# A graph network's batch loop written out, with additive rows set between head rows

## What was changed

- The loop of seven turns is written out in the program; all waits are on constants, and the increments behind them go.
- In the loop's order the pairs of rows of ADD1 alternate with the pairs of head 1. Two pairs of ADD2 stand among the last rows of head 3. The epilogue's order stays.
- A head's results are no longer transposed back before they are scaled. The sums (features on partitions) stay as they are; the inverse sums of the exponentials are spread to 128 x 128 by VectorE, transposed by TensorE, and GpSimd multiplies both. The transposes of z (z0, z1) and ScalarE's copies of them go; the projection for GAT2 takes four steps over 64 features in place of two over 128.
- ScalarE's copy out of the sums of a pair waits, behind a head's pair, until GpSimd has finished that pair.
- The projection's low half (VectorE) is a task of its own, and the projections are at other steps: those of the next batch's head 0 are at the end of the turn, where they were at its start.

```diff
     order = [pair for u, hn in ((0, 1), (1, 2), (2, 1), (3, 2)) for pair in pairs_of(u, hn)] + [None] * GAP
     tasks = [("before", "xn", 0, c) for c in range(NC)]
-    tasks += [("before", name, 0, g) for g in range(2) for name in ("proj", "hn")]
+    tasks += [("before", name, 0, g) for g in range(2) for name in ("proj", "low", "hn")]
     for u in range(H - 1):
         for g in range(2):
-            tasks += [(NB * u + 4 + 5 * g, "proj", u + 1, g), (NB * u + 5 + 5 * g, "hn", u + 1, g)]
+            first = NB * u + 5 + 4 * g
+            tasks += [(first, "proj", u + 1, g), (first + 1, "low", u + 1, g), (first + 2, "hn", u + 1, g)]
+    tasks += next_head(NB * (H - 1))
     end = NB * H
-    tasks += [(end - 4, "z0", GAT2, 0), (end - 3, "z1", GAT2, 0), (end - 1, "z0", GAT2, 1), (end, "z1", GAT2, 1)]
-    tasks += [(end + 1, "proj", GAT2, 0), (end + 3, "z0", GAT2, 2), (end + 4, "z1", GAT2, 2), (end + 5, "hn", GAT2, 0)]
-    tasks += [(end + GAP - 1, name, GAT2, 3) for name in ("z0", "z1")]
-    tasks += [(end + GAP - 1, name, GAT2, 1) for name in ("proj", "hn")]
+    tasks += [(end, "proj", GAT2, 0), (end + 1, "low", GAT2, 0), (end + 4, "hn", GAT2, 0)]
+    tasks += [(end + GAP - 1, name, GAT2, 1) for name in ("proj", "low", "hn")]
...
+def next_head(first):
+
+    tasks = [(first + (2, 3, 4, 5.5)[c], "xn", 0, c) for c in range(NC)]
+    for g in range(2):
+        at_g = first + 7 + 4 * g
+        tasks += [(at_g, "proj", 0, g), (at_g + 1, "low", 0, g), (at_g + 2, "hn", 0, g)]
+    return tasks
+
+
 def loop_order():
 
     heads = [pair for u, hn in ((0, 1), (1, 2), (2, 1), (3, 2)) for pair in pairs_of(u, hn)]
-    return pairs_of(GAT2, 2) + heads[0:8] + pairs_of(ADD1, 0) + heads[8:32] + pairs_of(ADD2, 0)
+    first, second = pairs_of(ADD1, 0), pairs_of(ADD2, 0)
+    turns_about = [pair for both in zip(first, heads[8:16]) for pair in both]
+    return pairs_of(GAT2, 2) + heads[0:8] + turns_about + heads[16:24] + second[0:1] + heads[24:28] + second[1:2] \
+        + heads[28:32] + second[2:8]
 
 def main_loop():
...
     tasks = []
     for c in range(NC):
         n = CH * c
-        tasks += [((8, 9, 10, 11.5)[c], "xn", 0, c)]
         tasks += [(10 + n, "la", GAT2, c), (11 + n, "lb", GAT2, c), (13 + n, "lc", GAT2, c), (14 + n, "ld", GAT2, c)]
         tasks += [(15.5 + n, "xt", ADD1, c), (16 + n, "h", ADD1, c), (17 + n, "r", ADD1, c)]
         for unit in (ADD1, ADD2):
             end = at(order, unit, n + CH - 1)
             tasks += [(end + 7, "ra", unit, c), (end + 8, "rb", unit, c)]
-        xt = (53, 59, 71, 81)[c]
-        tasks += [(xt, "xt", ADD2, c), (xt + 1, "h", ADD2, c), (xt + 2, "r", ADD2, c)]
-    for unit, times in ((0, (9.5, 11, 12, 13)), (1, (22, 23, 26, 27)), (2, (51, 52, 57, 58)), (3, (69, 70, 75, 76))):
+        xt = (65.5, 67.5, 69.5, 71.5)[c]
+        tasks += [(xt, "xt", ADD2, c), (xt + 0.5, "h", ADD2, c), (xt + 1.5, "r", ADD2, c)]
+    for unit, firsts in ((1, (21, 27)), (2, (46, 54)), (3, (74, 77))):
         for g in range(2):
-            tasks += [(times[2 * g], "proj", unit, g), (times[2 * g + 1], "hn", unit, g)]
+            at_g = firsts[g]
+            tasks += [(at_g, "proj", unit, g), (at_g + 1, "low", unit, g), (at_g + 2, "hn", unit, g)]
+    tasks += next_head(80)
     last = at(order, H - 1, NB - 1)
-    tasks += [(last - 4, "z0", GAT2, 0), (last - 3, "z1", GAT2, 0), (last, "z0", GAT2, 1), (last + 1, "z1", GAT2, 1)]
-    tasks += [(last + 2, "proj", GAT2, 0), (last + 4, "z0", GAT2, 2), (last + 5, "hn", GAT2, 0)]
-    tasks += [(last + 6, "z1", GAT2, 2), (last + 8, "z0", GAT2, 3), (last + 9, "z1", GAT2, 3)]
-    tasks += [(last + 10, "proj", GAT2, 1), (last + 11, "hn", GAT2, 1)]
+    tasks += [(last + 1, "proj", GAT2, 0), (last + 2, "low", GAT2, 0), (last + 5, "hn", GAT2, 0)]
+    tasks += [(last + 9, "proj", GAT2, 1), (last + 10, "low", GAT2, 1), (last + 11, "hn", GAT2, 1)]
...
-def run_segments(eng, counts, run):
+    def __init__(self, sem):
+        self.sem, self.n = sem, 0
+
+
+def run_segments(run):
 
     run(PROLOGUE)
-    with eng.Fori(0, B - 1) as b:
-        enter_loop(counts, b)
+    for _ in range(B - 1):
         run(LOOP)
-        leave_loop(counts)
     run(EPILOGUE)
...
-def stand_alone_wait(eng, sem, value, gates):
-
-    eng.wait_ge(sem, value)
-    eng.sem_inc(gates, 1)
...
             def finish(row):
 
-                p, unit, pair = row.pair, row.unit, slice(row.t - 1, row.t + 1)
-                dst = z[:, pair, unit * D:(unit + 1) * D] if unit < H else y[:, pair, :]
+                p, unit = row.pair, row.unit
+                wait(copied_c, copied_c.n + p + 1)
+                if unit < H:
+                    dst = zt[:, unit, row.t // 2, :]
+                    nc.gpsimd.tensor_tensor(dst, ot[:], ob[:].rearrange("p r n -> p (r n)"), ALU.mult)
+                    drain_link(pool)
+                    nc.gpsimd.tensor_scalar(dst, dst, bhs[:, unit:unit + 1], None, ALU.add).then_inc(out_done, 1)
+                    return
+                dst = y[:, row.t - 1:row.t + 1, :]
                 scales = rc[:, row.place - 1:row.place + 1].unsqueeze(2).to_broadcast([P, 2, D])
-                wait(copied_c, copied_c.n + p + 1)
                 drain_link(pool)
                 wait(rc_c, rc_c.n + p + 1)
                 if not row.gat:
...
                     return
                 nc.gpsimd.tensor_tensor(dst, ob[:], scales, ALU.mult)
                 drain_link(pool)
-                bias = (bhs[:, unit, :] if unit < H else bos[:]).unsqueeze(1).to_broadcast([P, 2, D])
-                nc.gpsimd.tensor_tensor(dst, dst, bias, ALU.add).then_inc(out_done, 1)
+                nc.gpsimd.tensor_tensor(dst, dst, bos[:].unsqueeze(1).to_broadcast([P, 2, D]),
+                                        ALU.add).then_inc(out_done, 1)
...
-                elif name in ("z0", "z1"):
-                    k = int(name[1])
-                    px_free()
-                    if k == 0:
-                        z_c.n += 1 if c else (H - 1) * NC + 1
-                        wait(z_c)
-                    for q in range(CH):
-                        last = nc.tensor.transpose(px[:, q * P:(q + 1) * P],
-                                                   z[:, c * CH + q, k * P:(k + 1) * P], ident[:])
-                    last.then_inc(zt_psum, 1)
-                    px_used(zt_c)
                 elif name == "proj":
                     px_free()
-                    wait(zt_c if unit == GAT2 else xn_c)
+                    if unit == GAT2:
+                        z_c.n += 2 if c else (H - 1) * NC + 2
+                    wait(z_c if unit == GAT2 else xn_c)
+                    heads = H if unit == GAT2 else 1
                     for q in range(CH):
                         own = slice(q * P, (q + 1) * P)
-                        for k in range(2 if unit == GAT2 else 1):
+                        for u in range(heads):
                             for side in range(2):
+                                part = slice(side * D, (side + 1) * D)
                                 if unit == GAT2:
-                                    weights, moving = wo[:, k, :], zt[:, side, k, own]
+                                    weights, moving = wo[part, u, :], zt[part, u, CH * c + q, :]
                                 else:
                                     first = (2 * c + side) * BANK + q * P
                                     weights, moving = wh[:, unit, :], xt[:, first:first + P]
-                                last = nc.tensor.matmul(px[side * D:(side + 1) * D, own], weights, moving,
-                                                        start=(k == 0), stop=(k == 1 or unit != GAT2))
+                                last = nc.tensor.matmul(px[part, own], weights, moving,
+                                                        start=(u == 0), stop=(u == heads - 1))
...
             def turn_back(row):
 
-                wait(ot_c, ot_c.n + row.pair + 1)
+                if row.unit < H:
+                    wait(rc_c, rc_c.n + row.pair + 1)
+                    turned = rcw[:]
+                else:
+                    wait(ot_c, ot_c.n + row.pair + 1)
+                    turned = ot[:]
                 px_free()
-                nc.tensor.transpose(px[:, 0:P], ot[:], ident[:]).then_inc(back_ready, 1)
+                nc.tensor.transpose(px[:, 0:P], turned, ident[:]).then_inc(back_ready, 1)
                 px_used(back_c)
...
             def take_sums(row):
 
                 if row.pair or back_c.n:
-                    wait(back_c, back_c.n + row.pair)
+                    used = out_c if where[0].behind_head(row) else back_c
+                    wait(used, used.n + row.pair)
                 wait(pv_c, pv_c.n + row.pair + 1)
                 nc.scalar.copy(ot[:], po[:, 0:P]).then_inc(ot_ready, 1)
...
                 pair = slice(row.place - 1, row.place + 1)
                 wait(exp_c, exp_c.n + row.k + 1)
```

(106 more changed lines are left out.)

115 lines of the change are left out of this document (56 added, 59 removed).

## The program it belongs to

```python
x = _layernorm(x + _L0(x, W0, a0, adj))                       # gated sums over neighbours
# L1: four heads, then one more of the same kind on their results
h = jnp.einsum('bnc,hdc->bhnd', x, Wh)
out_h = softmax(where(mask, h @ h.T, NEG)) @ h + bh           # per head
z = leaky_relu(concat_heads(out_h), 0.2)                      # 2048 x 256
h2 = jnp.einsum('bnk,dk->bnd', z, Wo)
out2 = softmax(where(mask, h2 @ h2.T, NEG)) @ h2 + bo
x = _layernorm(x + (_layernorm(leaky_relu(out2, 0.2)) * gamma + beta))
# L2 and L3: additive attention, slopes 0.01 and 0.2
e = leaky_relu(left[:, :, None] + right[:, None, :])          # left, right: Xw @ a_l, Xw @ a_r
x = _layernorm(x + softmax(where(mask, e, NEG)) @ Xw)         # twice
```

## Baseline

| | |
|---|---|
| time, median of 3 runs | 5901.94 us (5892.9 to 5911.97) |
| profiled execution, its own time | 5898.7 us |
| its span | 5896.9 us |
| granted TensorE clock, mean | 0.965 |
| busy: PE, PEld, DVE | 5353.8, 4553.0, 4219.7 us |
| busy: ACT, POOL | 3775.6, 1881.5 us |
| chain that ended last | PE 72%, issue 8%, DVE 5%, ACT 4%, DVEq 4% |

### Its profile

One profiled execution on the slowest core, in us unless ns is written; L12 is line 12 of the kernel. 1 busy time (PEld: TensorE's weight loads), 2 busy tenths in 40 slices (PEclk: granted clock), 3 DMA queues, 4 the chain that ended last, 5 costly groups with the idle time before them and its releaser, 6 DMA issues.

```text
span 5896.9 us, 163797 instructions
## 1 busy us (share of the span) xinstructions
PE 5353.8 (91%) x52610; PEld 4553.0 (77%) x52610; DVE 4219.7 (72%) x7321; ACT 3775.6 (64%) x5553; POOL 1881.5 (32%) x1724
## 2 busy tenths in 40 slices
PE   8499899989999898998989899998989989899966
PEld 7388787877788787887878777886878878787755
DVE  5666577667776778667786677767787677866766
ACT  3265567566766767666676667667576675766665
POOL 4300034042510525024250434206150152503366
PEclk9699999999999999999999999999999999999988
DMA  5200000000000000000000010000000001000000
GB/s 176 58 13 9 16 13 9 9 9 20 9 9 9 11 22 5 13 9 15 18 5 13 6 24 9 9 9 10 19 9 13 6 12 24 5 13 5 13 1 5
DMA packets 124202, 97.07 MB, mean 16 GB/s; under 512 B 94432, under 2 KB 97248, under 8 KB 123360
## 3 DMA queue, kind: packets, MB, share of 16 engines
q1 hardware_dynamic: 123360, 86.24, 5.9%
HBM read 35.35 MB, written 8.91 MB: 8 GB/s over the span
## 4 chain that ended last, share of the span: by engine, by line
PE 72%; issue 8%; DVE 5%; ACT 4%; DVEq 4%; POOLq 2%; POOL 1%; ACTq 0%; DMA 0%; SPq 0%
PE po L1059 23%; PE tp L1039 23%; PE pss L1027 10%; PE pss L1028 10%; DVEq L255 3%; ACT rows L1228 2%; POOLq L255 2%; DVE rows L1314 2%; PE px L985 2%; PE px L1047 2%; DVE pt L1326 1%; PE px L1002 1%; ACT pss L1208 1%; PE px L959 1%; PE px L969 1%
## 5 line engine op out<-in xcount | busy, mean ns | idle before, releaser
L1039 PE MATMUL tp<-ident,rows 128*128 128x128 f32 x14336 | 1992.8, 279 | 244.5 <-DVE pt L1326 193.5
L1326 DVE COPY pt<-tp 128x512 f32<-128x512 f32 x2048 | 1339.6, 686 | 957.7 <-PE tp L1039 942.3
L1228 ACT ACTIVATE rows<-rows,nm 128x2048 f32<-128x2048 f32 x896 | 1794.6, 2003 | 327.8 <-DVE nm L1314 315.3
L1039 PEld LDWEIGHTS tp<-ident,rows 128*128 128x128 f32 x14336 | 1611.8, 143 | 508.6 <-issue 457.7
L1059 PE MATMUL po<-pt,hn 128*64 128x128 f32 x28672 | 1805.4, 280 | 57.5 <-ACT ot L1189 57.3
L1059 PEld LDWEIGHTS po<-pt,hn 128*64 128x64 f32 x28672 | 1591.3, 139 | 217.3 <-issue 217.1
L1181 ACT COPY pt<-tp 128x512 f32<-128x512 f32 x1536 | 841.8, 590 | 708.9 <-PE tp L1039 702.1
L863 POOL TENSOR_TENSOR rows<-sr,mask 128x2048 f32<-128x2048 f32 x256 | 1049.2, 4101 | 154.1 <-PE tp L1039 145.9
L1027 PE MATMUL pss<-ha 128*128 128x512 f32 x2560 | 1064.5, 416 | 27.5 <-issue 13.9
L1028 PE MATMUL pss<-ha,hb 128*128 128x512 f32 x2560 | 1012.0, 395 | 0.0
L1314 DVE CUSTOM_DVE_ANT_0 rows<-pss,mask,nm 128x1024 f32<-128x1024 f32 x640 | 821.5, 1284 | 203.1 <-issue 201.2
(11 more groups left out here) (108 smaller groups left out, 3220.2 us busy)
## 6 DMA issues: line engine op xcount, KB each, us to landing
hb<-ha SPq DMA_DIRECT2D x160, 128.0 KB, 2.3
ha<-hb SPq DMA_DIRECT2D x160, 128.0 KB, 2.3
adjb<-in_adj SPq DMA_DIRECT2D x32, 512.0 KB, 5.4
xin<-x SPq DMA_DIRECT2D x34, 128.0 KB, 2.3
xb<-in_x SPq DMA_DIRECT2D x16, 256.0 KB, 2.9
x<-t SPq DMA_DIRECT2D x16, 256.0 KB, 2.4
xb<-x SPq DMA_DIRECT2D x8, 512.0 KB, 3.9
out<-xb SPq DMA_DIRECT2D x32, 128.0 KB, 3.3
```

Of the source, the lines that this page charges most:

```text
L1039: last = nc.tensor.transpose(tp[q % 2][:, r * P:(r + 1) * P], rows[:, row.slot, jb * P:(jb + 1) * P], ident[:])
L1228: nc.scalar.activation(rows[:, row.slot, :], rows[:, row.slot, :], ACT.Exp, scale=-1.0, bias=nm[:, row.place, 1:2], accum_out=rs[:, row.pl ...
L1326: nc.vector.tensor_copy(pt[:, CH * q:CH * (q + 1), row.k % SLOTS, :], tp[q % 2][:].rearrange("p (j n) -> p j n", n=P)).then_inc(pt_dve, 1)
```

## Timing with the edit

Change in run time: -3.2%.

The changed kernel takes 5714.27 us, median of 4 runs (5711.41 to 5716.08), against 5898.52 us before: a ratio of 0.968 with a 95% interval of 0.967 to 0.970, 184 us less. The profiled execution took 5713.95 us with a span of 5712.2 us at a mean granted clock of 0.978.

The account below looks back on a forecast made before the run. TensorE was taken to bind wherever rows of dot products run, and both rows once interleaved. Gains of 12, 9 and 5 us make 26 us a turn, 182 us in seven: 5725 us, range 5640 to 5825.

Parts of the forecast that it names:

- Constant waits promise little; I count nothing: Whole loop: waits on constants were given no gain, because the prologue, already on constants, ran at nearly the loop's pace.
- the prologue's 5.88 us a row: Pace taken for the prologue, which waits on constants, set against 5.98 us a row in the loop's heads.
- ADD1's rows leave 15 us idle a turn, 12 come back: First additive unit: 16 rows leave TensorE 15 us idle; interleaved with head rows, 12 us a turn return.
- adding up busy times: An additive plus a head row: ScalarE 8.5 us, VectorE 8.7, TensorE 10.5, against 11.4 now; so TensorE binds both.
- 9 us a turn around ADD2, 5 us for the moved preparation: Second additive unit: transposes go, two pairs move, 9 us net; stretch after it: next head's preparation leaves, 5 us.
- The wait that was read, ScalarE's 77.4 us for z's transposes: Around the second additive unit: ScalarE's copies of the heads' transposed results waited 77 us in all, and go.
- the rows around the second additive unit at 6.7 us: Rows there cost 94 / 14 = 6.7 us, 1.25 us above the first unit's, about 20 us a turn.
- The way to a slower kernel: Interleaved stretch: ScalarE's copy waits for GpSimd behind 4 us maskings, 1 us per head pair; 5950 us, chance 0.07 slower.

## Review

### Why the prediction was right, and where its sum was wrong

The forecast was 5725 us with a range of 5640 to 5825; 5714 us were measured, and a turn is 25.2 us shorter where 26 were forecast. The total is right by luck: one large miss and several smaller ones cancelled. The main cause of the outcome is one that was counted as nothing: the loop written out, with constant waits and without the increments, gave 94 of the 184 us.

- **"Constant waits promise little; I count nothing" is the step that failed.** The kernel before with only its loop written out, waits on constants and the increments behind them dropped took 5804 us against 5897 us: 94 us, half of the gain. With the increments kept it took 5843 us, so the loop with its register values is 55 us and the increments are 39 us. The reasoning compared "the prologue's 5.88 us a row" with the loop's 5.98 us, but its window, 1000 to 1100 us, lies in the first turn of the loop: the prologue's rows run from 269.0 to 631.4 us, and the loop's first exponential starts at 674.2 us. So it compared the loop with the loop. The prologue's 63 steps from row to row, in the view of the exponentials' line:

```profile
269.00:631.40 362.40, 131.99 (x126) 1.00 0.04 10
```

  That is 5.75 us a row. This row could not have told the price either. The prologue's waits have the same increments as the loop's, and it stays at 5.74 us a row when they go; and it holds head rows alone, where TensorE is busy almost without a break and hides the other engines' links, as head 2's stretch stayed at 96.5 us through both steps. VectorE's link between the two halves of an additive row of the loop, in the median, shrank from 0.32 to 0.24 us with constants in place of register values and to 0.13 us without the increment. The increments cost where rows hang on such chains between engines: the additive rows (ADD1 fell from 85.9 to 83.1 us a turn) and the epilogue, which was on constants all along and still fell from 357.2 to 345.5 us when they went; there the granted clock also rose, from 0.85 to 0.87, so not all of this need be the links. The loop also cost at its edge. The gap between the exponentials across it was 9.2 to 9.7 us at the six edges between turns and 6.0 to 6.3 us with the loop written out, about 21 of the 55 us.
- **"ADD1's rows leave 15 us idle a turn, 12 come back" was mis-sized by a factor of four.** The changed kernel with these rows put back in a block, and the projections behind them at steps that fit, took 5735 us: the interleaving is 21 us, 3 us a turn, not 12. Part of the 15 us was not there to win: it was the increments' (the 85.9 to 83.1 us above). For the rest, adding up busy times assumed that TensorE would run through once no engine was overbooked. It still idled 11.6 us of the interleaved 174.6 us, against 13.0 us with the block, and 11.5 us of that were waits of transposes for VectorE's copies. Over the kernel, interleaving took TensorE's waits for ScalarE's copy out of the sums from 69.4 to 36.3 us, and its waits for VectorE's copies went from 158.3 to 193.3 us: one neighbour's waits were traded for the other's. Two transpose buffers make this a hand-over within each row, and interleaving rows did not shorten it. That such a hand-over rather than a sum of work binds there is read from the waits; a third buffer was not tried.
- **"9 us a turn around ADD2, 5 us for the moved preparation": 98 us in all expected, 69 us measured.** The heads' results left transposed, with the small moves of tasks, took the written-out kernel from 5804 to 5771 us, 33 us. The moved preparation and two pairs of ADD2 among head rows took it to 5735 us, 36 us. The places were right: the stretch of head 3 and ADD2 fell from 201.8 to 189.7 us with the first step, GAT2 from 98.0 to 91.4 us with the second, when the preparation left it. The reason given for the first was only partly right. The wait that was read, ScalarE's 77.4 us for z's transposes, is not the one that cost: TensorE itself waited 33.7 us for z's transposes and 31.8 us at projections in the kernel with only its loop written out, and these waits are gone. What was not counted is the other side. Head 2's stretch rose from 96.5 to 102.5 us; with the second unit's preparation moved there and z's transposes kept it rose by 6.1 us too, while head 3 and ADD2 fell by 4.5 us, so this move is no gain. Head 0's rose from 102.9 to 108.0 us, and TensorE's waits for VectorE's copies rose from 157.2 to 199.0 us.
- **TensorE's clock is a term that the sum lacks.** It took the rows around the second additive unit at 6.7 us from a stretch whose granted clock was 0.89, and did not ask what brings the clock back. In the traces the granted clock is at one of two levels, 1.00 (2.4 GHz) or 0.50 (1.2 GHz). In the kernel with only its loop written out two turns did the same work in head 3 and ADD2: one took 198.1 us at a mean clock of 0.97, the other 203.9 us at 0.93. Over its seven turns such a stretch is about 0.45 us longer for each us at the lower level. Time at that level in this stretch was 23.4 us a turn in the kernel before, 21.5 us with the loop and the increments gone, and 6.3 us with the heads' results left transposed. By an estimate from these numbers, 15.2 x 0.45 = 7 of the 12 us that this stretch lost in that step went with the clock. The falls of the clock came behind waits of TensorE. With the loop written out it fell 39 times in this stretch over the seven turns, and behind 25 of these falls the longest idle time of TensorE was a wait for z's transposes or for a projection. With the results left transposed 11 falls are left, none behind such a wait. One such wait, before the change (start, duration, idle before); the granted clock then went to its lower level from 2679.4 to 2682.8 us:

```profile
2678.23 0.63 PE L969 MATMUL px<-ident,z 128*128 128x128 f32 x4 [2.45 <-ACT ob L1196]
```

  That these waits brought the clock down is read from the order in time; no kernel changed the waits alone.
- **The way to a slower kernel did not come.** It was ScalarE's copy out of the sums waiting for GpSimd's product behind 4 us maskings. Over the whole changed kernel that copy waited 3.8 us for it (7 times, 0.5 us at most), where 1 us for each of 32 pairs a turn was feared. The changed kernel's chain of waits from 2200 to 2245 us, in the interleaved stretch, shares by line:

```profile
by line: PE po L1067 36.0%; PE tp L1042 34.6%; PE pss L1030 8.3%; PE pss L1031 8.2%; DVE pt L1333 7.8%; PE px L1055 2.9%; issue 2.4%; DVEq L1269 0.2%
```

It runs over TensorE and VectorE's copies (DVE pt); neither GpSimd nor ScalarE's copy is on it. GpSimd's drains hold 6% of the whole span's chain against 2% before, but 11% with the loop alone written out, where ScalarE has no such wait, so they are not its doing.

The Trainium skill, in "VectorE: DVE Perf Modes", section "The DRAIN you can't avoid", says that a semaphore on each of eight copies costs nothing beyond one on the last. The increments here are instructions of their own between a wait and the work, and a trace with and without them differs: the rule does not carry over to them, and by it alone the 39 us would have been forecast as nothing. The Trainium skill's advice in the same page's "Rules for kernel authors" to count operations rather than semaphores can be followed here if such an increment is counted as an operation.

The kernels ran in different comparisons, with the kernel before between 5897 and 5912 us; parts of 20 to 40 us are good to about 10 us, their order less so, and in another order of undoing them they need not add up alike. Nor is every part of the gain parted: the results left transposed were not run without the small moves of tasks, one of which sets VectorE's low half of a projection apart (VectorE's waits in front of it fell from 125.6 us with the loop written out to 21.6 us in the changed kernel), and the moved preparation was not run without the two pairs of ADD2. Of the loop's 55 us that are not its edge, most lie around ADD2 (204.9 to 200.9 us a turn), where time at the lower clock also fell, from 23.4 to 15.6 us a turn; how much is register values on the way there is open.

### What to carry to other kernels

To ask what the bookkeeping around waits costs, compare stretches that hang on links between engines, not those where one engine is busy throughout, and be sure that the stretch taken as free of it is free of all of it. Busy times that add up to less than the pace of the slowest engine promise a filled pipeline only where buffers let it run ahead; look first at which buffer the idle engine waits for. When rows are put in another order, every wait that counts "all issued so far" changes its meaning: one unit's projections moved ahead of a row cost 69 us here (5804 against 5735 us). Read a slow stretch with its granted clock beside it: where TensorE idles often, as around ADD2 here, a wait that goes can bring back clock as well as its own length.

### What the runs showed of the hardware that was not expected

- Between two VectorE instructions a drain, a wait on a value worked out in registers and an increment that nobody reads took 0.32 us; with a constant in place of the register value 0.24 us; without the increment too 0.13 us (medians over 224 rows). Over the kernel, in every engine, the increments came to 39 us for 17606 instructions (149270 in the kernel with them, 131664 without).
- After a wait of 6.01 us TensorE's dot products of 128x512 took 0.63 us each, where they take 0.40 us in later rows; the mean granted clock of the 16 us around was 0.79.
- A reciprocal spread to 128 x 128 took 944 ns on VectorE where one of 128 x 2 took 0.15 us and a plain copy of four times as many elements 686 ns. That is (944 - 150) / 126 = 6.3 ns an element. The Trainium skill ("VectorE: DVE Perf Modes", section "First, the fixed hardware budget") describes the reciprocal as an iterated divide with a repeat count of 8; the trace agrees in kind, as the plain copy takes 686 / 512 = 1.3 ns an element. All 256 reciprocals are 242 us of VectorE's time, and where TensorE sets the pace they cost nothing: the prologue, from its first exponential to the loop's, took 402.7 us with them and 403.5 us with narrow ones, both with the loop written out and without increments.
- VectorE's small tasks, done in the order of its program, held up TensorE. In head 0 of the changed kernel the projection's low half falls into a step with two layer-norm tasks:

```profile
2137.61 1.10 DVE L1284 TENSOR_TENSOR hb<-hc,ha 64x512 fp32r<-64x512 f32 x1
2138.73 0.85 DVE L1284 TENSOR_TENSOR ha<-hc,hb 64x512 fp32r<-64x512 f32 x1
2139.61 0.69 DVE L1333 COPY pt<-tp 128x512 f32<-128x512 f32 x1
```

The copy that TensorE's next transposes wait for stands behind both: they start after 1.84 us of idle time, and the two exponentials around lie 8.7 us apart, where rows without tasks take 5.7 us.
